# A long convolution fed by shifted copies: three transfers per buffer on two issuing engines, and encodings spread over four places

**Profile.** The page is one execution under the profiler, slowest core; times in us unless marked ns, Lnnn a source line. Parts: engine busy times, 40 slices in busy tenths (PEclk is TensorE's granted clock), DMA queues, the critical chain, the costliest instruction groups (busy, mean ns, idle before and its releaser), DMA issues. The chain is left out here.

```text
span 4789.4 us, 115495 instructions
## 1 busy us (share of the span) xinstructions
PE 3730.1 (78%) x47614; PEld 1968.0 (41%) x47614; DVE 2553.0 (53%) x3415; ACT 1823.6 (38%) x3298; POOL 120.1 (3%) x185
## 2 busy tenths in 40 slices
PE   1499999999999999999965544499999997555554
PEld 0234444444444444444422444456666664222222
DVE  6355555555555555556526622288888885311111
ACT  0244444444444444444424100055454544333332
POOL 0000000000000000000002000000000000000000
PEclk9699999999999999999987555599999999755555
DMA  6432233332332233223205000000000000000000
GB/s 121 91 77 68 69 78 71 70 85 69 80 71 69 65 85 82 68 69 77 53 11 118 24 5 5 4 9 13 9 9 9 9 13 1 1 18 0 18 18 18
DMA packets 99364, 218.74 MB, mean 46 GB/s; under 512 B 42939, under 2 KB 51267, under 8 KB 98979
## 3 DMA queue, kind: packets, MB, share of 16 engines
q1 hardware_dynamic: 92003, 193.60, 18.1%
q0 software_dynamic: 6976, 19.29, 1.5%
HBM read 49.09 MB, written 25.37 MB: 16 GB/s over the span
## 5 line engine op out<-in xcount | busy, mean ns | idle before, releaser
L449 PE MATMUL ps<-conv_hi,cw_glu_hi 128*128 128x512 f16 x2048 | 783.6, 383 | 9.1 <-DVE conv_lo L665 5.3
L451 PE MATMUL ps<-conv_hi,cw_glu_lo 128*128 128x512 f16 x2048 | 779.9, 381 | 0.0
L450 PE MATMUL ps<-conv_lo,cw_glu_hi 128*128 128x512 f16 x2048 | 779.9, 381 | 0.0
L1683 PE MATMUL ps<-rn_yx,fw_vw 128*32 128x32 f32 x4096 | 331.4, 252 | 315.7 <-ACT rn_yx L1694 313.5
L675 DVE SCALAR_TENSOR_TENSOR conv_th<-ps,cw_bglu,conv_th 128x512 f32<-128x512 f32 x256 | 192.2, 751 | 549.8 <-PE ps L451 548.8
L434 PE MATMUL ps<-conv_zb,cw_toep 64*32 64x64 f32 x8192 | 287.6, 219 | 134.5 <-DMA conv_za<-conv_zt 128.4
L1683 PEld LDWEIGHTS ps<-rn_yx,fw_vw 128*32 128x32 f32 x4096 | 193.5, 141 | 453.6 <-ACT rn_yx L1694 451.2
L449 PEld LDWEIGHTS ps<-conv_hi,cw_glu_hi 128*128 128x128 f16 x2048 | 200.5, 98 | 434.9 <-issue 125.0
L1694 ACT ACTIVATE rn_yx<-ps 64x32 f32<-64x32 f32 x1024 | 195.6, 191 | 426.2 <-PE ps L1683 426.0
L434 PEld LDWEIGHTS ps<-conv_zb,cw_toep 64*32 64x32 f32 x8192 | 247.3, 107 | 245.8 <-issue 245.8
L538 ACT ACTIVATE conv_th<-ps,cw_bglu 128x512 f32<-128x512 f32 x256 | 175.4, 685 | 362.6 <-PE ps L451 362.6
(11 more groups left out here) (330 smaller groups left out, 6177.4 us busy)
## 6 DMA issues: line engine op xcount, KB each, us to landing
conv_zb<-conv_zt SPq DMA_DIRECT2D x256, 132.0 KB, 2.4
conv_za<-conv_zt SPq DMA_DIRECT2D x256, 132.0 KB, 2.4
conv_zb<-conv_zt SPq DMA_DIRECT2D x256, 131.9 KB, 2.4
conv_za<-conv_zt SPq DMA_DIRECT2D x256, 131.9 KB, 2.4
prep_xall<-in_x_dram SPq DMA_DIRECT2D x8, 1024.0 KB, 29.4
conv_xin<-in_x_dram SPq DMA_DIRECT2D x32, 256.0 KB, 3.5
conv_xo<-in_x_dram POOLq DMA_DIRECT2D x64, 128.0 KB, 2.6
conv_tokens<-conv_xo POOLq DMA_DIRECT2D x64, 128.0 KB, 2.4
```

Source lines behind the costliest of these rows:

```text
L449: pe.matmul(o, w.glu_hi[:, k, col], t.hi[:, par, k, tok], start=(k == 0), stop=False)
L450: pe.matmul(o, w.glu_hi[:, k, col], t.lo[:, par, k, tok], start=False, stop=False)
L451: mm = pe.matmul(o, w.glu_lo[:, k, col], t.hi[:, par, k, tok], start=False, stop=(k == CH - 1))
L1683: mm = pe.matmul(ps[k:k + Q, n % 8, 0:B], f.vw[:, k:k + Q], t.yx[:, n, :], start=True, stop=True)
```

**Starting point.**

| what | value |
|---|---|
| median of three runs | 4795.27 us (4793.19 to 4797.31) |
| profiled execution, its own time | 4790.91 us |
| its span | 4789.4 us |
| mean granted TensorE clock | 0.859 |
| PE busy, whole span | 3730.1 us (78%) |
| DVE / ACT / POOL busy | 2553.0 / 1823.6 / 120.1 us |
| PE busy in 600 to 1400 us | 755.60 of 800 us, clock 1.00 |

**Reference program.**

```python
u = group_norm(x).reshape(32, 64, 1024)
h = jnp.einsum('bdl,de->ble', u, W_enc) + b_enc            # encode: 64 -> 512
z = jnp.swapaxes(h, 1, 2)
y = causal_conv(z, K) + D[:, None] * z                     # 32 taps per channel, from the S4D parameters
y = gelu(jnp.swapaxes(y, 1, 2))
g = y @ W_glu + b_glu                                      # 512 -> 1024
g = g[..., :512] * sigmoid(g[..., 512:])
h = layernorm(h + g)
x = x + (h @ W_dec + b_dec)                                # 512 -> 64
```

**Change tried.** For each chunk and item, `za` now holds channels 64 to 127 and `zb` channels 0 to 63 of the chunk (before, each held half of either). Each buffer is filled by three transfers instead of four: one of 64 rows as they lie and two of 32 rows shifted. SyncE issues those of `za`, POOL those of `zb`, each with semaphores of its own. POOL's loads and stores of `xo` are regrouped by item and placed between its transfers for chunk 0 and chunk 1, and after chunk 3. The Toeplitz weights and the output rows of the small matmuls are permuted to match. On TensorE and ScalarE, the four encodings of a chunk stand before, between and behind the two GLU halves of step 3c, and before those of step 3c+1; before, there were two between the halves and two behind them. The `toeplitz` jobs keep their places.

```diff
-                                o, lag, own = C * r + Q * half, half ^ kind, 2 * r + kind
+                                o, lag, own = C * r + Q * half, half ^ (1 - r), 2 * kind + r
...
-    WIN = 8 * 16
+    WIN = 3 * 16
...
         def copied(eng, G0, c, b):
-            after(eng, win[b][c], WIN * (G0 + 1))
+            for landed in (wa[b][c], wb[b][c]):
+                after(eng, landed, WIN * (G0 + 1))
+
+        def windows(eng, passed, z, own, landed, G0, c, b):
+            flat = lambda a, p, n: a[p:p + n, b, :, :].rearrange("p i k -> p (i k)")
+            hold(eng, passed, s.tr, 8 * G0 + 2 * c + b + 1)
+            if b == 0 and (not isinstance(G0, int) or G0 or c):
+                hold(eng, passed, s.tp_ps, NP * G0 + 4 * c)
+            for at, cnt, frm, lag in ((Q, C, own, 0), (0, Q, own, 1), (Q + C, Q, own + Q, 1)):
+                out, src = flat(z, at, cnt), flat(t.zt, frm, cnt)
+                eng.dma_start(out[:, lag:], src[:, 0:Q * K1 - lag]).then_inc(landed[b][c], 16)
...
-                def windows(G0, c, b):
-                    flat = lambda a, p: a[p:p + Q, b, :, :].rearrange("p i k -> p (i k)")
-                    hold(sp, s.sp_passed, s.tr, 8 * G0 + 2 * c + b + 1)
-                    if b == 0 and (not isinstance(G0, int) or G0 or c):
-                        hold(sp, s.sp_passed, s.tp_ps, NP * G0 + 4 * c)
-                    for dst, own in ((t.zb, 0), (t.za, Q)):
-                        for r in range(2):
-                            here, there = C * r + own, C * r + Q - own
-                            sp.dma_start(flat(dst, here), flat(t.zt, here)).then_inc(win[b][c], 16)
-                            sp.dma_start(flat(dst, there)[:, 1:], flat(t.zt, here)[:, :-1]).then_inc(win[b][c], 16)
-
                 def body(g, more):
                     if more:
                         load(g + 2, 0)
                     for c in range(CH):
                         for b in range(GB):
-                            windows(g + 1, c, b)
+                            windows(sp, s.sp_passed, t.za, C, wa, g + 1, c, b)
...
-                                o = Q * (2 * r + q)
+                                o = Q * (2 * q + r)
...
-                        first, second = [], []
-                        if nxt and n % 3 == 0 and n < 12:
-                            first += [(encode, 4 * (n // 3)), (encode, 4 * (n // 3) + 1)]
-                            second += [(encode, 4 * (n // 3) + 2), (encode, 4 * (n // 3) + 3)]
-                        if nxt and n % 3 != 2 and n >= 3 and n < 15:
-                            k = 4 * (n // 3 - 1) + 2 * (n % 3)
-                            first.insert(1, (toeplitz, k))
-                            second.insert(1, (toeplitz, k + 1))
...
+                        c, r = n // 3, n % 3
+
+                        def jobs(place):
+                            if not nxt:
+                                return
+                            e = 4 * c + place if r == 0 and c < CH else 4 * c + 3 if r == 1 and place == 0 and c < CH else None
+                            k = 4 * (c - 1) + 2 * r + place - 1 if r < 2 and 0 < c <= CH and place else None
+                            for f, x in ((toeplitz, k), (encode, e)) if place == 1 else ((encode, e), (toeplitz, k)):
+                                if x is not None:
+                                    f(g + 1, 1 - par, x)
+                        jobs(0)
                         if this:
                             glu(g, par, n, 1)
-                        between(first)
+                        jobs(1)
                         if this:
                             glu(g, par, n, 0)
-                        between(second)
+                        jobs(2)
...
+                def exchange(g, e, after_item):
+
+                    for j in (2 * e, 2 * e + 1) if after_item else ():
+                        item, at = g * GB + e, BK * (j % 2)
+                        dst = t_d[item] if isinstance(item, int) else t_d[bass.ds(item, 1)].squeeze(0)
+                        hold(pool, s.pool_passed, s.t_ready, NT * g + j + 1)
+                        pool.dma_start(dst[:, at:at + BK], t.xo[:, j % 2, :]).then_inc(s.t_out, 16)
+                    if after_item:
+                        hold(pool, s.pool_passed, s.t_out, 16 * (NT * g + 2 * e + 2))
...
+                    for k in range(2):
+                        pool.dma_start(t.xo[:, k, :], src[:, 16 * k:16 * k + 16, :].rearrange("c h w -> c (h w)")).then_inc(xo_in[k], 16)
+
+                def body(g, nxt):
+                    if nxt:
+                        for b in range(GB):
+                            windows(pool, s.pool_passed, t.zb, 0, wb, g + 1, 0, b)
+                    if not isinstance(g, int) or g > 0:
+                        exchange(g - 1, 1, True)
+                    if nxt:
+                        for c in range(1, CH):
+                            for b in range(GB):
+                                windows(pool, s.pool_passed, t.zb, 0, wb, g + 1, c, b)
+                    if not isinstance(g, int) or g >= 0:
+                        exchange(g, 0, True)
```

More of the change, by code:

```diff
@@ L361, in conv @@
         dec, v, rs, msq = t.dv[0:C, :], t.dv[C + Q:P, :], t.rm[0:C, :], t.rm[C + Q:P, 0:BK]
-        s = sems(nc, ctx, "conv", "x_in xo_in0 xo_in1 nrm u_ready e_ps e_sb blank tr win00 win01 win02 win03 win10 win11 win12 win13 tp_ps gelu_done y_ready hi_ready "
+        s = sems(nc, ctx, "conv", "x_in xo_in0 xo_in1 nrm u_ready e_ps e_sb blank tr wa00 wa01 wa02 wa03 wa10 wa11 wa12 wa13 wb00 wb01 wb02 wb03 wb10 wb11 wb12 wb13 tp_ps gelu_done y_ready hi_ready "
                           "lo_ready gate_ps glu_ps r_ps th_ready gs s_ready sq_ready dec_ps msq_ready v_ready ln rs_ready mul t_ready t_out passed sp_passed pool_passed")
         xo_in = [s.xo_in0, s.xo_in1]
-        win = [[s.win00, s.win01, s.win02, s.win03], [s.win10, s.win11, s.win12, s.win13]]
+        wa = [[s.wa00, s.wa01, s.wa02, s.wa03], [s.wa10, s.wa11, s.wa12, s.wa13]]
+        wb = [[s.wb00, s.wb01, s.wb02, s.wb03], [s.wb10, s.wb11, s.wb12, s.wb13]]
         def copied(eng, G0, c, b):
-            after(eng, win[b][c], WIN * (G0 + 1))
+            for landed in (wa[b][c], wb[b][c]):
[8 more added lines that the diff above has]
+                eng.dma_start(out[:, lag:], src[:, 0:Q * K1 - lag]).then_inc(landed[b][c], 16)
         with nc.Block() as block:
@@ L420, in encode, with toeplitz @@
                     pe.matmul(EP, w.enc_lo[:, P * c:P * c + P], rhs, start=False, stop=True).then_inc(s.e_ps, 1)
-                def toeplitz(G0, k):
+                def toeplitz(G0, par, k):
                     c, kk = k // 4, k % 4
@@ L425, in toeplitz @@
                         for b in range(GB):
-                            hold(pe, s.passed, win[b][c], WIN * (G0 + 1))
+                            hold(pe, s.passed, wa[b][c], WIN * (G0 + 1))
+                            hold(pe, s.passed, wb[b][c], WIN * (G0 + 1))
                     if not isinstance(G0, int) or NP * G0 + k > 0:
@@ L566, in body, with jobs @@
                     for n in range(NP):
+                        c, r = n // 3, n % 3
+                        def jobs(place):
+                            if not nxt:
+                                return
+                            e = 4 * c + place if r == 0 and c < CH else 4 * c + 3 if r == 1 and place == 0 and c < CH else None
+                            k = 4 * (c - 1) + 2 * r + place - 1 if r < 2 and 0 < c <= CH and place else None
+                            for f, x in ((gelu, k), (z_out, e)) if place == 1 else ((z_out, e), (gelu, k)):
+                                if x is not None:
+                                    f(g + 1, x)
+                        jobs(0)
                         if this and n >= 5 and n % 4 == 1:
@@ L606, in _ @@
             def _(pool):
[L607 to L617, removed]
@@ L619, in _ @@
-                pool.memset(t.zt[:, :, :, :], 0.0).then_inc(s.blank, 1)
[L620 to L629, removed]
+                def exchange(g, e, after_item):
[6 more added lines that the diff above has]
+                        hold(pool, s.pool_passed, s.t_out, 16 * (NT * g + 2 * e + 2))
+                    nxt = g * GB + e + 1
+                    if isinstance(nxt, int) and nxt == B:
+                        return
+                    src = i.x[nxt] if isinstance(nxt, int) else i.x[bass.ds(nxt, 1)].squeeze(0)
+                    for k in range(2):
+                        pool.dma_start(t.xo[:, k, :], src[:, 16 * k:16 * k + 16, :].rearrange("c h w -> c (h w)")).then_inc(xo_in[k], 16)
@@ L631, in _ @@
+                pool.memset(t.zt[:, :, :, :], 0.0).then_inc(s.blank, 1)
+                exchange(-1, 1, False)
+                body(-1, True)
+                body(0, True)
+                with pool.Fori(1, GN - 1) as g:
+                    body(g, True)
+                body(GN - 1, False)
+                exchange(GN - 1, 1, True)
             @block.vector
```

(2 more changed lines are left out.)

**Forecast.** TensorE sets the convolution block's pace, lacking mainly copy and encoding waits; nearly full DMA engines limit the copy gain. 26 + 48 + 3, about 75 us, less reappearing waits, taken as 68 us: 4727 us, range 4680 to 4770.

**After the run.** Run time went down by 2.1%.

| | before | changed |
|---|---|---|
| median | 4794.23 us (4 runs, 4784.43 to 4797.31) | 4691.24 us (4 runs, 4688.83 to 4693.35) |
| profiled execution, its own time / span | 4790.91 / 4789.4 us | 4688.83 / 4687.3 us |
| mean granted TensorE clock | 0.859 | 0.858 |
| PE busy in 600 to 1400 us | 755.60 us | 788.36 us |
| POOL busy, whole span | 120.1 us | 314.9 us (194.2 us of it are its own issues of the copies) |

The ratio is 0.9786, 95% interval 0.9774 to 0.9798: about 103 us faster.

A forecast was written before the change was run, and what follows sets the result against it.

The forecast's parts named there:

- The encodings, about 26 us: TensorE's waits in the overlapped groups for ScalarE to empty the encoding bank, about 26 us, would go nearly whole.
- The copies, 45 to 50 us: TensorE's waits for shifted copies: bursts end about 0.9 us sooner, so 53 waits give back 45 to 50 us, not 84.
- If the shares overstate how full the DMA engines are: Alternative for the convolution block's copies: all copy waits go, time about 4670 us; no chance of its own given.
- The first group, 3 us: First group of the convolution block: its four long waits each gain the same 0.9 us, 3 us in the sum.
- A little less for waits that reappear: Waits reappear elsewhere once TensorE is denser, so 68 us is taken instead of about 75 us.
- Twelve issues out in about 4 us: Per chunk, twelve copy issues on two engines would be out in about 4 us; sixteen took from 1193.43 to 1202.92.
- POOL late with its transfers: POOL's transfers start or land later than SyncE's: 1.5 us more per chunk over 64 chunks, about 4865 us; slower overall 0.06.

**Why the time fell by 103 us.**

The main cause is that sixteen transfers per chunk no longer pass one after another through SyncE's queue. TensorE has 11.24 us of other work (median) between a chunk's first issue and the job that needs its last landing. With sixteen issues on SyncE, one about every 0.63 us, the last transfer was issued only after 10.1 us and landed after 12.5, so TensorE waited in 51 of 60 bursts. The first row below is the kernel before; the others have the whole change in place and differ only in the count of the transfers and in who issues them. Landings, the longest wait and the clock drops are those of the 60 bursts in the 15 overlapped groups.

| transfers per chunk, issued by | median time | last landing after the first issue, median | copy waits in the block | longest wait | clock drops |
|---|---|---|---|---|---|
| 16, SyncE (before) | 4794.23 us | 12.5 us | 128.4 us | 2.7 us | 4 |
| 16, SyncE | 4789.68 us | 12.6 us | 143.8 us | 2.6 us | 18 |
| 12, SyncE | 4700.59 us | 11.5 us | 76.2 us | 1.4 us | 0 |
| 12, SyncE and POOL (the change) | 4691.24 us | 11.0 us | 64.6 us | 1.4 us | 0 |
| 16, SyncE and POOL | 4677.53 us | 10.9 us | 57.8 us | 1.3 us | 0 |

The rows were not all measured together: the kernel before took 4789.77 us beside the second row and 4795.99 us beside the third and fifth. Either relief, fewer issues or a second issuing engine, is enough. The plainest pair is the second row and the last: the same sixteen transfers, layout and encodings, with only half of the issues moved to POOL, and 112 us less (117 by the ratios to the kernel before). In the second row the spread encodings still did away with their own waits, and the kernel was no faster than the one before: longer copy waits and the clock drops took it back.

Point by point:

- *The encodings, about 26 us, since neighbouring encodings no longer wait for ScalarE to empty their bank.* Right in kind. With the encodings spread and nothing else changed, the kernel gained 23.3 us; added to the new transfers they gave 31.5 us (4722.72 to 4691.24). Their waits on ScalarE fell from 29.4 us to 2.7 us; 3.3 us without a releaser came in their place. With the old transfers, they lengthened the copy waits from 128.4 to 140.3 us.
- *The copies, 45 to 50 us, because the DMA engines were nearly full at 207 to 220 GB/s and a full share meant 228 GB/s.* The step was that a burst would end only 0.9 us sooner. This is the term that was mis-sized. The ceiling was worked out from one queue's share of busy time. From 3 to 8 us into a burst, in the mean of 60 bursts, the kernel before moved 198 GB/s at a share of 0.87 and the changed one 252 GB/s at 1.03, and the last landing came 1.5 us sooner (12.5 to 11.0 us). The copy waits fell by 64 us, and with the transfers changed alone the kernel took 73 us less. What was foreseen is close to what twelve transfers on SyncE's queue alone do: landing 1.0 us sooner, copy waits down by 52 us.
- *If the shares overstate how full the DMA engines are, all copy waits go, and the time is about 4670 us.* This alternative came nearer than the forecast. The rate did rise above 228 GB/s, and of 82.7 us of copy waits in the overlapped groups 60.9 went; 24 of the 60 bursts still ended in a wait, of up to 1.4 us. Its own terms, 84 + 26 + 3.6 us, lead to about 4682 us and not to 4670.
- *The first group, 3 us, four waits shorter by 0.9 us each.* The four long waits did fall by 2.9 us together, but the first product of the GLU started at 237.93 us instead of 245.37, 7.4 us sooner, with shorter stretches between the waits and the clock at 0.81 instead of 0.74 over 150 to 300 us.
- *A little less for waits that reappear (68 us taken, where 26 + 48 + 3 is 77).* Such waits did appear, about 5.4 us with no releaser. But three gains were not in the sum: the clock drops after long copy waits, 7.2 us of clock time before, are gone; so are 3.8 us in which GLU products waited for VectorE, which went with the spread encodings; and the first group gave more than its waits. About 5 us were lost in the landmark stage, whose length differs between kernels (352 to 362 us) though its code is the same.
- *Twelve issues out in about 4 us.* POOL's six took 3.07 us; SyncE's six took 8.15 us in the same burst, so SyncE was held back while it issued. The last issue of a burst came 4.9 us after the first in the median, and that no longer set the end: the last landing followed 6.2 us behind it.
- *POOL late with its transfers, the way to a slower kernel.* It did not happen: `zb`, filled by POOL, was the last to arrive in 3 of 20 waits at 600 to 2200 us, `za` in 17. POOL's issue took 0.51 us against SyncE's 0.59 before.

The forecast of 4727 us was thus too high by 36 us, with the direction, the two kinds of waits and their order right. Some 13 us of this are the copy term (61 us of waits gone where 48 were foreseen); the rest is the gains that the sum left out or took off.

**What to carry to other kernels.**

Measure the slack before the burst: start of the first issue to the waiting job, less the wait. A burst of transfers costs only its excess over that slack, so the first microsecond saved is worth far more than the next: twelve instead of sixteen issues on one queue landed 1.1 us sooner and gave 89 us, the second queue on top landed 0.5 us sooner and gave 7 to 9 us. To see what bounds a burst, compare the time from issue to landing. Where it stays at its lowest for every transfer (2.4 us here), the pace of the issues is the bound, and fewer issues or a second issuer helps; where it grows along the burst (a median of 4.4 to 5.5 us after the change), the DMA engines are. A DMA share near 1 on one queue does not show that the engines are at their most; and a short wait that repeats may cost clock as well as time, so look at the granted clock right behind the longest ones.

**What the runs showed of the hardware.**

- SyncE issued a copy of 32 rows every 0.63 us. The last of sixteen went out 10.1 us after the first (median), and a copy landed 2.4 us behind its issue (median).
- Two queues moved more than one with the same bytes and the same twelve transfers: in the mean of 60 bursts, from 3 to 8 us into each, 252 GB/s at a share of 1.03 against 227 GB/s at 0.95 on SyncE alone. Sixteen transfers on SyncE alone moved 198 to 200 GB/s at 0.87 to 0.88. The Trainium skill, "DMA: Bandwidth & Descriptors", Issuing engines are not separate DMA queues, says that issuing from several engines saves only the time of the issues. That time was the bound with sixteen copies, and splitting the same sixteen issues over SyncE and POOL took 112 us off. With twelve, SyncE's issues still took 8.3 us of a burst, so the runs do not tell how much of the higher rate is saved issue time.
- Cutting 64 rows into two transfers of 32 did no harm with two queues (226 to 287 GB/s within a burst): the convolution block was 7.4 us shorter in the traces.
- A wait of 1.9 to 2.6 us in a stretch that is otherwise fully busy can drop TensorE's clock from 2.4 to 1.2 GHz for some microseconds. In the three traces with such waits there are 34 drops between 260 and 2260 us, each beginning within 1.5 us of the end of one; in the four traces whose longest wait there was 1.3 to 1.4 us there is none. Not every such wait is followed by a drop, and the share differs from kernel to kernel: 7.2, 21.4 and 32.4 us of clock time in three kernels whose copy waits were 128, 140 and 144 us.
- The last transfer of a burst can land well after the rest. In the changed kernel's burst from 1111.64, the last two packets with data, 4220 bytes each on SyncE's queue, started at 1122.48 and 1122.92, when all others were done, and TensorE's wait ended at 1124.12. A window of 1122 to 1124 us shows next to nothing of them, a DMA share of 0.03. Why these packets started late was not tried.
